# First attention of a two-layer kernel: steps of two key tiles instead of one

### What is the reference?

```python
x = x + 0.5 * _L0_ffn_ref(_layernorm(x), ...)
x = x + _L0_attn_ref(_layernorm(x), ...)
x = x + 0.5 * _L0_ffn_ref(_layernorm(x), ...)
x = x + 0.5 * _L1_ffn_ref(_layernorm(x), ...)
x = x + _L1_attn_ref(_layernorm(x), ...)
x = x + 0.5 * _L1_ffn_ref(_layernorm(x), ...)

# _L0_attn_ref
q = (x @ Wq.T).reshape(b, t, N_HEADS, HEAD_DIM)
kv_latent = x @ Wkv_down.T
k = (kv_latent @ Wk_up.T).reshape(b, t, N_HEADS, HEAD_DIM)
v = (kv_latent @ Wv_up.T).reshape(b, t, N_HEADS, HEAD_DIM)
scores = jnp.einsum('bqhd,bkhd->bhqk', q, k) * HEAD_DIM ** (-0.5)
attn = jax.nn.softmax(scores, axis=-1)
out = jnp.einsum('bhqk,bkhd->bqhd', attn, v)
return out.reshape(b, t, N_HEADS * HEAD_DIM) @ Wo.T
```

### What does the change do?

Layer 0 gets steps of two key tiles (B = units = 2): four score chunks, and one V product over two key tiles (two tiles by two chunks, eight matmuls in the trace), issued between the third and the fourth chunk of the next step rather than behind its last one. A head has 16 steps, two row-max turns in each; AHEAD becomes 12 (it was 8 there); the output transposes of unit 0 stand in round 6 of 16, where they stood in round 15 of 32. ScalarE waits for `pv_done` once per step of four chunks. For layer 1 B is 1, and nothing changes.

```diff
--- before.py
+++ after.py
@@ -85,8 +85,9 @@
         self.U = units
         self.G = NC4 // units
         self.W = P // self.G
-        self.STEPS = units * NT
-        self.CH = self.STEPS * self.G
+        self.B = units
+        self.STEPS = units * NT // self.B
+        self.CH = self.STEPS * self.B * self.G
         self.MPS = 32 // self.STEPS
 
         self.terms = [(0, 0), (0, 1), (1, 0)] + ([(1, 1)] if hd * 4 <= 96 else [])
@@ -167,7 +168,8 @@
     H, HD, G, W, U, STEPS, CH = sh.H, sh.HD, sh.G, sh.W, sh.U, sh.STEPS, sh.CH
     MCH, SLOTS, SBANKS, SHIFT = 32, 8, 3, 3
     TURNS = MCH + 1 + U
-    AHEAD = 12 if sh.MPS == 2 else 8
+    AHEAD = 12
+    B, QS, UNIT_STEPS = sh.B, sh.B * sh.G, NT // sh.B
     LEAD = MCH + AHEAD + 1
     with ExitStack() as ctx:
         sc = Scope(nc, ctx, prefix)
@@ -211,7 +213,7 @@
         own_step = sc.sem("own_step")
         norm_step = sc.sem("norm_step")
         block = ctx.enter_context(nc.Block())
-        FREE_STEPS = SLOTS // G
+        FREE_STEPS = SLOTS // QS
 
 
 
@@ -220,7 +222,7 @@
         def round_turns(with_next, with_second):
             out = []
             for r in range(STEPS):
-                if U == 2 and r == NT + 2 - SHIFT:
+                if U == 2 and r == UNIT_STEPS + 1 - SHIFT:
                     out.append((r, "x", 0))
                 if r == STEPS - 1:
                     out.append((r, "x", U - 1))
@@ -386,16 +388,18 @@
 
             def probs_v(h, par, s):
 
-                kt = s % NT
-                pe.wait_ge(exp_done, h * CH + (SBANKS + G * (s + 1)))
-                if kt == 0:
-
-                    pe.wait_ge(o_copied, h * U + (s // NT + 1))
+                pe.wait_ge(exp_done, h * CH + (SBANKS + QS * (s + 1)))
+                if s % UNIT_STEPS == 0:
+
+                    pe.wait_ge(o_copied, h * U + (s // UNIT_STEPS + 1))
                 if s == 0:
                     pe.wait_ge(v_in, h + 1)
-                for g in range(G):
-                    last = pe.matmul(ps_o[g * W:(g + 1) * W, :], vh[par][:, kt, :], probs[:, (s * G + g) % SLOTS, :],
-                                     start=(kt == 0), stop=(kt == NT - 1))
+                for b in range(B):
+                    kt = s % UNIT_STEPS * B + b
+                    for g in range(G):
+                        last = pe.matmul(ps_o[g * W:(g + 1) * W, :], vh[par][:, kt, :],
+                                         probs[:, (s * QS + b * G + g) % SLOTS, :],
+                                         start=(kt == 0), stop=(kt == NT - 1))
                 last.then_inc(pv_done, 1)
 
             def step(h, par, s, between, before, loads_of):
@@ -406,13 +410,15 @@
                     pe.wait_ge(maxrow_in[par], loads_of * 16)
 
                 between = list(between)
-                for g in range(G):
-                    score_chunk(h, par, s * G + g)
+                for q in range(QS):
+                    if B > 1 and q == QS - 1 and before:
+                        probs_v(*before)
+                    score_chunk(h, par, s * QS + q)
                     if between:
                         between.pop(0)()
                 while between:
                     between.pop(0)()
-                if before:
+                if B == 1 and before:
                     probs_v(*before)
 
             pe.sem_inc(pv_done, FREE_STEPS)
@@ -458,9 +464,9 @@
             act.reg_load(scale, exp_scale[0:1, 0:1].bitcast(I32))
 
             def exps(h, s):
-                for q in range(s * G, (s + 1) * G):
+                for q in range(s * QS, (s + 1) * QS):
                     act.wait_ge(s_done, h * CH + (q + 1))
-                    if q == s * G:
+                    if q == s * QS:
 
                         act.wait_ge(pv_done, h * STEPS + (s + 1))
                     act.activation(probs[:, q % SLOTS, :], ps_s[:, q % SBANKS, :], ACT.Exp,
@@ -468,13 +474,13 @@
 
             def copy_out(h, par, unit):
 
-                act.wait_ge(pv_done, h * STEPS + (FREE_STEPS + (unit + 1) * NT))
+                act.wait_ge(pv_done, h * STEPS + (FREE_STEPS + (unit + 1) * UNIT_STEPS))
                 act.copy(o_sb[unit if U == 2 else par][:, :], ps_o[:, :]).then_inc(o_copied, 1)
 
             def one(h, par, kind, loads):
                 for s in range(1, STEPS):
                     exps(h, s)
-                    if s == NT:
+                    if U == 2 and s == UNIT_STEPS:
                         copy_out(h, par, 0)
                 if kind != "last":
                     exps(h + 1, 0)
```

### What does the profiler show before the change?

How to read it: one execution, slowest core, us unless ns; L and a number is a source line. 1 busy time by engine, 2 the same in 40 slices (tenths; PEclk the granted TensorE clock), 3 DMA queues, 4 the chain that set the end, 5 groups by cost and what they waited for, 6 DMA issues and landing times. The chain is left out here.

```text
span 2387.4 us, 35113 instructions
## 1 busy us (share of the span) xinstructions
PE 1912.2 (80%) x10194; PEld 855.8 (36%) x10196; DVE 1453.4 (61%) x2554; ACT 1149.2 (48%) x2198; POOL 409.1 (17%) x480
## 2 busy tenths in 40 slices
PE   3977999999999593676346999999999999747730
PEld 3951222222223592366220232333333332325730
DVE  5457666666641545744269788888888886283522
ACT  1441455555565251123110777777777778512310
POOL 1231000000000122176540000000000000007746
PEclk9986899999999795888665999999999999878965
DMA  4122011111000113046321000000000000003642
GB/s 172 35 66 75 27 28 27 27 27 27 14 1 21 34 33 130 27 137 130 110 62 23 14 14 9 9 16 11 9 14 13 9 9 5 8 11 93 159 92 62
DMA packets 84426, 106.96 MB, mean 45 GB/s; under 512 B 15041, under 2 KB 65473, under 8 KB 83570
## 3 DMA queue, kind: packets, MB, share of 16 engines
q1 hardware_dynamic: 71538, 79.69, 10.6%
q0 software_dynamic: 12800, 26.24, 5.6%
HBM read 65.84 MB, written 27.46 MB: 39 GB/s over the span
## 5 line engine op out<-in xcount | busy, mean ns | idle before, releaser
L466 ACT ACTIVATE a2s_probs<-a2s_ps_s 128x512 f32<-128x512 f32 x1024 | 574.3, 597 | 216.2 <-PE a2s_ps_s L384 203.4
L500 DVE TENSOR_REDUCE a2s_half_max<-a2s_ps_m 128x1 f32<-128x1024 f32 x512 | 602.8, 1219 | 117.6 <-PE a2s_ps_m L361 117.6
L466 ACT ACTIVATE a1s_probs<-a1s_ps_s 128x512 f32<-128x512 f32 x512 | 294.6, 597 | 248.1 <-PE a1s_ps_s L384 240.2
L500 DVE TENSOR_REDUCE a1s_half_max<-a1s_ps_m 128x1 f32<-128x1024 f32 x256 | 311.5, 1224 | 165.0 <-PE a1s_ps_m L361 164.2
L384 PE MATMUL a2s_ps_s<-a2s_sq,a2s_sk 98*128 98x512 f16 x1024 | 352.2, 384 | 5.1 <-ACT a2s_probs L466 5.1
L361 PE MATMUL a2s_ps_m<-a2s_mk,a2s_mq 96*128 96x512 f16 x1024 | 324.4, 400 | 21.2 <-DMA a2s_mk<-parts_k 14.1
L397 PE MATMUL a1s_ps_o<-a1s_probs,a1s_vh 128*64 128x512 f32 x1024 | 277.2, 620 | 0.4 <-ACT a1s_o_sb L472 0.2
L397 PE MATMUL a2s_ps_o<-a2s_probs,a2s_vh 128*32 128x512 f32 x2048 | 273.6, 606 | 0.1
L384 PEld LDWEIGHTS a2s_ps_s<-a2s_sq,a2s_sk 98*128 98x128 f16 x1024 | 97.2, 96 | 316.1 <-ACT a2s_probs L466 230.0
L384 PE MATMUL a1s_ps_s<-a1s_sq,a1s_sk 98*128 98x512 f16 x512 | 192.0, 387 | 3.3 <-ACT a1s_probs L466 3.3
L361 PE MATMUL a1s_ps_m<-a1s_mk,a1s_mq 96*128 96x512 f16 x512 | 170.4, 418 | 14.7 <-DMA a1s_mk<-parts_k 8.2
(11 more groups left out here) (487 smaller groups left out, 2268.7 us busy)
## 6 DMA issues: line engine op xcount, KB each, us to landing
all_experts<-in_L_experts SPq DMA_DIRECT2D x1, 6144.0 KB, 21.2
m3g_x_in<-m3g_x_places SPq DMA_DIRECT2D x24, 256.0 KB
y_by_expert<-m3e_y SPq DMA_DIRECT2D x24, 256.0 KB, 3.1
m4g_x_in<-m4g_x_places SPq DMA_DIRECT2D x24, 256.0 KB, 3.2
y_by_expert<-m4e_y SPq DMA_DIRECT2D x24, 256.0 KB
all_experts<-in_L_w SPq DMA_DIRECT2D x1, 4104.0 KB
xn_rows<-all_xn SPq DMA_DIRECT2D x4, 1024.0 KB, 5.1
a1s_mq<-parts_q SPq DMA_DIRECT2D x24, 128.0 KB, 2.8
```

Source lines behind the costliest of these rows:

```text
L466: act.activation(probs[:, q % SLOTS, :], ps_s[:, q % SBANKS, :], ACT.Exp, scale=scale).then_inc(exp_done, 1)
L500: dve.reduce_max(half_max[:, of, c // 2, c % 2:c % 2 + 1], ps_m[:, slot, :], AX.X).then_inc(m_used, 1)
```

### How fast was the old version?

| what | value |
|---|---|
| time, median of 3 | 2388.99 us (2387.24 to 2390.01) |
| the profiled execution: its time / its span | 2389.3 us / 2387.4 us |
| PE busy | 1912.2 us, 80% of the span |
| DVE busy | 1453.4 us, 61% |
| ACT busy | 1149.2 us, 48% |
| a1s: first and last score matmul | 249.0 and 751.6 us |

### What did the forecast say?

TensorE was taken to bound the first attention. Terms of minus 24.1 and plus 19.9 us gave minus 4 us, so 2385.0 us, range 2378 to 2394; faster by over 0.2% 0.41, within 0.2% 0.36, slower 0.23.

### Did it help?

Change in run time: +0.67%.

| kernel | median | executions | ratio to the kernel before, 95% interval |
|---|---|---|---|
| before | 2388.73 us (2387.24 to 2390.01) | 4 | 1 |
| changed | 2404.85 us (2403.33 to 2405.55) | 4 | 1.0067 (1.0049 to 1.0084) |

What follows compares the result with a forecast made beforehand.

Steps and rivals of the forecast that it cites:

- hidden waits: Place not named: waits outside the sum, about 4 us in either direction, that left the verdict open.
- the strongest way to slower: First attention: the second half of a joined product costs its full 1.01 us, and the time ends at 2401 us.
- The joined product: First attention, 106 steps with turns: two adjoining fp32 products take 1.89 us, a step 3.75 instead of 3.96; minus 22.3 us.
- Two steps lost their turns: First attention: AHEAD 12 moves two more steps out of turns, from 3.96 to 3.08 us each; minus 1.8 us.
- Steps without turns: First attention, 22 steps: the third new score waits for a bank, so 3.30 us instead of 3.08; plus 4.8 us.
- Output transposes of unit 0: First attention: transposes in the step of their copy hold TensorE up, 8 x 1.17 us; plus 9.4 us.
- Four more turns ahead: First attention: four more row-max turns run ahead at VectorE's pace, 1.18 us each; plus 4.7 us.
- the last product: First attention: the last, longer product waits for its exponentials; plus 1 us.

### Why was the prediction wrong?

**Main cause of the outcome.** The kernel got 16.1 us slower because ScalarE's loop over the heads of the second attention, whose 294 instructions did not change, was moved in instruction memory by 64 instructions. It then stood over four blocks of 128 instead of three, and each of the six jumps back had to wait for its target to be fetched: 14.5 us of ScalarE waits in six pieces where there had been none, 30 more instruction packets of 8 KB, and 808.6 us instead of 792.3 for that attention. From each of these jumps to ScalarE's next instruction it took 2.57 to 2.96 us, where it had taken 0.26 to 0.28. With 64 idle instructions put in front of the loop the changed kernel took 2386.96 us, slightly less than the kernel before (ratio 0.9985, 0.9975 to 0.9995). With the same 64 in the kernel before, that one took 2410.2 instead of 2389.1 us. With 16, too few to free the loop of its fourth block, the changed kernel stayed at 2407.2. A block here is the stretch between two fetches in the trace.

The Trainium skill, "Runtime: NRT & Kernel Launch", section "Instruction fetch mechanics", says that a taken branch whose target isn't in the window held on chip forces a fetch by DMA before execution goes on. The trace agrees: an 8 KB packet of instructions was fetched within each of the six waits, 0.9 to 1.5 us behind the jump. The page gives blocks of 16 KiB, or 256 instructions; here ScalarE's packets were of 8 KB and came 128 instructions apart, and the measurement decides.

**The step that failed.** The forecast was 2385.0 us, 4 us less than before, between 2378 and 2394. Its sum held terms of the first attention only and put every other stage, the second attention with it, at nothing. That stage measured 16.3 us more. That the change leaves it alone is true of its instructions and their order, but not of their place. The range had no room for it: hidden waits were allowed for at about 4 us. And the strongest way to slower that was named (the second half of the product over two key tiles at its full 1.01 us) did not happen: that half added 0.86 us.

**The joined product: right, its gain a little undersized.** The change puts two fp32 products with V back to back, in steps of four score chunks; most steps also hold "turns", the row-max matmuls and transposes between the chunks. The second product was put at 0.88 us and the step with turns at 3.75 us. The joined product took 1.87 us to the next score, the step 3.71. Over 106 such steps that is 27.1 us less (3.708 against 3.964) instead of 22.3. Two steps lost their turns because row-max work now runs further ahead, which saves another 1.7 us.

**Steps without turns: right.** 3.30 us was forecast because the third new score needs the PSUM bank of the chunk that was issued behind the product; the trace has 3.27, with TensorE waiting for exactly that exponential. Two such steps took 3.09 before, so over 22 it is 3.8 us more (forecast 4.8).

**Output transposes of unit 0 (the first half of the queries): right.** They now wait for ScalarE's copy of the output, which is made in the same step. In six of eight heads the step that holds them took 5.57 us, 1.86 more than its neighbours, where the transposes cost 0.44 before; over the eight heads 14.1 us instead of 3.5, or 10.6 more (forecast 9.4).

**Four more turns ahead: right.** From the first row-max matmul to the first score it took 53.0 us instead of 48.3, the 4.7 us that were forecast. What precedes the first product and follows the start of the last, beyond the steps counted, came to 0.6 us more (forecast 1, for the last product alone).

**Waits that were not forecast.** A head has 64 chunks and there are three banks; 64 is not a multiple of 3, so the first chunk of a head uses the same bank as the last of the head before it. The two used to have a V product between them. Now the last chunk is issued behind the product and the next head's first follows at once:

```profile
315.36 0.39 PE L386 MATMUL a1s_ps_s<-a1s_sq,a1s_sk 98*128 98x512 f16 x1
315.79 0.60 ACT L472 ACTIVATE a1s_probs<-a1s_ps_s 128x512 f32<-128x512 f32 x1 [1.59 <-PE a1s_ps_s L386]
316.44 0.39 PE L386 MATMUL a1s_ps_s<-a1s_sq,a1s_sk 98*128 98x512 f16 x1 [0.69 <-ACT a1s_probs L472]
```

These are the last chunk of a head, its exponential, and the first chunk of the next head, which starts 1.08 us after the last instead of the 0.22 that lie between two scores elsewhere. Such a step took 4.57 us instead of 3.71: six times 0.86, or 5.2 us, where there was nothing before. With smaller differences in the first step and the last two heads it is 5.4 us. The transpose of the row maxima became the third turn of a step that otherwise has two, and waits for VectorE to release its slot:

```profile
305.92 0.23 PE L370 MATMUL a1s_ps_m<-all_ident_h,a1s_max_parts 128*32 128x128 f16 x1 [0.52 <-DVE a1s_half_max L506]
```

Its step took 4.46 us, 0.75 over, where it cost 0.16 before: 6 x 0.59 = 3.5 us. The step with the output transposes of unit 1 took 4.41 us, 0.70 over instead of 0.44: 6 x 0.26 = 1.6 us. Against these stands a gain that was not forecast: the first attention's loop waits for instructions at its two jumps in either kernel, and in the changed one for less. In the view of waits of the first attention, kernel before and changed kernel (total us, times, longest; "issue" is a wait for nothing that the profile records):

```profile
ACT a1s_probs L466 <- issue: 6.2, 2, 3.1
```

```profile
ACT a1s_probs L472 <- issue: 3.8, 2, 1.9
```

The steps with a jump in them, and one behind at the lower clock, lost 1.8 + 1.8 + 1.6 = 5.2 us before and 0.7 + 0.6 = 1.3 us after: 3.9 us less.

**The sum of the first attention.** -27.1 - 1.7 + 3.8 + 10.6 + 4.7 + 0.6 + 5.4 + 3.5 + 1.6 - 3.9 = -2.5 us, which is what the trace has for that stage. The forecast of -4 us came close partly by luck. The waits that it left out, 10.5 us, were nearly made up by what it also left out or undersized: 3.9 us at the jumps and 4.8 us of the joined product's gain. The changed kernel with the second loop back on three blocks has the time that this sum spoke of: 2386.96 us, forecast 2385.0.

**What stays open.** How much of the loss is the wait itself and how much the clock is read from one execution only. From one jump to the next the second attention took 93.9 us before, and 97.7, 96.3, 96.3, 97.5, 96.0 and 96.4 us after. The two long ones hold a drop of the granted clock: after TensorE had stood for 2.09 and 1.93 us in stretches otherwise busy, it fell to its lower level, 1.2 GHz, for 3.4 us. The second of them:

```profile
1707.80:1711.20 3.40, 3.40 (x11) 1.70 (x10) 1.42 (x3) 1.63 (x3) 0.00 (x0) 0.51 0.00 0
```

That puts a jump at about 2.4 us without such a drop and 3.7 with one, so some 14 of the 16.6 us by which the six passes grew are the waits themselves. Why only some of the waits are followed by a drop was not tried. Their length alone does not decide it: TensorE's longest stop there, 2.31 us before 1900.23, was followed by none. Nor is it known why a pass has five fetches over four blocks.

### What carries over to other kernels?

An edit that changes how many instructions an engine runs ahead of a hot loop can move that loop over one more block of instruction memory and cost each of its jumps back a fetch, in a stage that the edit does not touch. When a kernel with loops moves by more than the edited stage explains, compare stage by stage, then look for waits called "issue" at the jump and at the packets of the instruction queue, and test with idle instructions ahead of the loop. In a schedule with a ring of PSUM banks, look at the seam between heads too: issuing a chunk behind the long product instead of ahead of it takes away the cover under which the wrap of the ring was free.

### What did the hardware show that had not been expected?

- ScalarE's instructions were fetched in 8 KB pieces, one for every 128. A loop of 294 instructions ran without any fetch while it lay over three such blocks, and with five per pass while it lay over four, although by the fetch times the fourth held only about four of its instructions.
- A jump back to a block that had to be fetched left ScalarE idle for 2.2 to 2.6 us before its next exponential (14.5 us for six), and TensorE for 1.9 to 2.3 us.
- Sixty-four idle semaphore increments made a kernel 17.9 us faster, and another 21.1 us slower.
- Two fp32 products of 64 columns by 512 back to back cost 1.87 us where one alone costs 1.01, each counted to the start of the next fp16 score: the second adds 0.86 us.
